# Router logits moved into the normalisation stage, unread products added on TensorE, gate and scatter steps renumbered

## The edit

`layer_norm_stage` gets the router of layers 1 and 2: the logits of a group are made right behind the turning of the next one, all in one bank, and VectorE copies them once at the end. The eight logits jobs leave the attention stages, and the gate's pieces and the scatters take earlier steps. `keep_running` issues products of the identity with itself, 512 columns wide, that nobody reads: 5 ahead of the transposes of each normalisation, 5 in the route stage of layer 0, 4 in each quantised block. In the quantised blocks the orders on TensorE and VectorE change too.

```diff
+def keep_running(nc, k, into, times):
+    for _ in range(times):
+        nc.tensor.matmul(k.psum[into][:, :], k.ident[:, :], k.ident[:, :].unsqueeze(1).to_broadcast([P, CT, P]), start=True, stop=True)
...
@@ layer_norm_stage
+                if router is not None:
+                    sp.dma_start(router[0], router[1]).then_inc(s.router_loaded, 16)
...
+                if router is not None:
+                    dve.wait_ge(s.logits_made, 1)
+                    nc.vector.tensor_copy(k.gate[:, :, :].rearrange("p t e -> p (t e)"), bank(k, 2)[:, 0:TILES * L1_E]).then_inc(s.logits_saved, 1)
...
+                def logits(g):
+                    if g == 0:
+                        pe.wait_ge(s.router_loaded, 16)
+                    pe.wait_ge(s.group_saved, g + 1)
+                    for t in range(CT * g, CT * (g + 1)):
+                        last = nc.tensor.matmul(bank(k, 2)[:, L1_E * t:L1_E * (t + 1)], k.xnT[:, P * t:P * (t + 1)], router[0], start=True, stop=True)
+                    return last
...
+                keep_running(nc, k, 7, 5)
                 for g in range(CHUNKS):
...
                     last.then_inc(s.group_turned, 1)
+                    if router is not None and g >= 1:
+                        logits(g - 1)
+                if router is not None:
+                    logits(CHUNKS - 1).then_inc(s.logits_made, 1)
@@ route_stage, TensorE
                 last.then_inc(s.turned, 1)
+                pe.wait_ge(s.dve_step, 2 + 2 * TILES - 14)
+                keep_running(nc, k, 7, 5)
@@ gates
-TAYLOR_GATE = Names(logits=(2, 3, 4, 5), centre=6, exp=7, share=8, compare_0=9, ... finish=17, renormalise=18)
-NARROW_GATE = Names(logits=(4, 5, 6, 8), centre=9, exp=10, share=10, compare_0=12, ... finish=22, renormalise=24)
+TAYLOR_GATE = Names(centre=2, exp=2, share=3, compare_0=4, ... finish=12, renormalise=13)
+NARROW_GATE = Names(centre=4, exp=5, share=6, compare_0=8, ... finish=18, renormalise=20)
@@ narrow_attention_stage, GpSimd
-    SEND_FROM = 12
+    SEND_FROM, PER_TURN = 11, 3
...
-                        for t in range(4):
-                            if t == 2:
-                                pool.wait_ge(s.scores_ready, 2 * m - 1)
-                            send_rows(nc, k, w, s, 4 * (m - SEND_FROM) + t)
+                        for t in range(PER_TURN):
+                            pool.wait_ge(s.scores_ready, 2 * m - 2 + t)
+                            send_rows(nc, k, w, s, PER_TURN * (m - SEND_FROM) + t)
@@ quantised_ffn_stage, TensorE
                     turn(u + 1)
+                    keep_running(nc, k, u % CHUNKS, 4)
                     second(u)
                     turn(u + 2)
                     second(u + 1)
+                    more(then)
                     turn(u + 3)
-                    more(then)
+                    second(u + 2)
                     more(then + 1)
-                    second(u + 2)
                     second(u + 3)
@@ quantised_ffn_stage, VectorE
                     add_bias(then)
+                    statistics(then)
+                    add_back(u + 2)
                     add_bias(then + 1)
-                    statistics(then)
                     statistics(then + 1)
                     moments(2 * blk + 2)
-                    add_back(u + 2)
                     add_back(u + 3)
```

More of the change, by code:

```diff
@@ L103, in wait, with layer_norm_stage @@
         self.engine.wait_ge(self.sem, self.n)
+def keep_running(nc, k, into, times):
+    for _ in range(times):
+        nc.tensor.matmul(k.psum[into][:, :], k.ident[:, :], k.ident[:, :].unsqueeze(1).to_broadcast([P, CT, P]), start=True, stop=True)
 def bank(k, i):
     return k.psum[i]
-def layer_norm_stage(nc, k, loads=(), first=None):
-    with signals(nc, "x_loaded", "weights_loaded", "dve_step", "moments_ready", "rstd_ready", "tile_normed", "group_turned", "group_saved") as s:
+def layer_norm_stage(nc, k, loads=(), first=None, router=None):
+    with signals(nc, "x_loaded", "weights_loaded", "dve_step", "moments_ready", "rstd_ready", "tile_normed", "group_turned", "group_saved", "router_loaded", "logits_made", "logits_saved") as s:
         with nc.Block() as block:
@@ L923, in slot_finish @@
     nc.vector.tensor_scalar(k.slot[:, :, :], k.slot_float[:, :, :], -1.0, float(SLOTS - 1), ALU.add, ALU.min).then_inc(s.slots_found, 1)
[L926 to L929, removed]
+TAYLOR_GATE = Names(centre=2, exp=2, share=3, compare_0=4, compare_1=5, mark_0=6, mark_1=7, top=7, pick=8, count=8, counted=9, tiles=10,
+                    places=11, finish=12, renormalise=13)
+NARROW_GATE = Names(centre=4, exp=5, share=6, compare_0=8, compare_1=9, mark_0=10, mark_1=12, top=12, pick=13, count=13, counted=14, tiles=16,
+                    places=17, finish=18, renormalise=20)
 def gate_at_step(nc, k, w, dve, s, step, g, at, renormalise):
@@ L976, in narrow_jobs @@
         early[g + 11].append(("y_turn", q, 0))
-    for i in range(CHUNKS):
-        late[NARROW_GATE.logits[i]].append(("logits", 0, i))
     late[NARROW_GATE.count].append(("counts", 0, 0))
@@ L1062, in _ @@
                     if m >= SEND_FROM:
-                        for t in range(4):
-                            if t == 2:
-                                pool.wait_ge(s.scores_ready, 2 * m - 1)
-                            send_rows(nc, k, w, s, 4 * (m - SEND_FROM) + t)
[L1067 to L1070, removed]
+                        for t in range(PER_TURN):
+                            pool.wait_ge(s.scores_ready, 2 * m - 2 + t)
+                            send_rows(nc, k, w, s, PER_TURN * (m - SEND_FROM) + t)
+                sent = PER_TURN * (2 * BATCH - SEND_FROM)
+                for i in range(2 * TILES - sent):
+                    g = N - V_AFTER + i // 2
+                    if i % 2 == 0:
+                        pool.wait_ge(s.weighed, g - V_AFTER + 1)
+                    else:
+                        pool.wait_ge(s.turned_ready, g - T_AFTER + 1)
+                    send_rows(nc, k, w, s, sent + i)
             @block.sync
@@ L1084, in do @@
                     tokens = slice(SEQ * q, SEQ * (q + 1))
[L1085 to L1089, removed]
+                    if what == "counts":
                         pe.wait_ge(s.marked, 2)
@@ L1219, in do @@
                     wait_made(dve, job)
-                    if what == "logits":
-                        ins = nc.vector.tensor_copy(k.gate[:, CT * i:CT * (i + 1), :].rearrange("p t e -> p (t e)"), jb[:, 0:CT * L1_E])
-                    elif what == "counts":
+                    if what == "counts":
                         ins = nc.vector.tensor_copy(k.count_parts[:, :], jb[:, 0:2 * P])
@@ L1284, in _ @@
                         do(job)
-                    if g == NARROW_GATE.centre:
-                        wait_saved(dve, ("logits", 0, CHUNKS - 1))
                     if g == NARROW_GATE.counted:
@@ L1309, in taylor_jobs @@
         slots[0][QUADS * q + 6].insert(0, ("output", q, 0))
-    for i in range(CHUNKS):
-        slots[2][TAYLOR_GATE.logits[i]].append(("logits", 0, i))
     slots[2][TAYLOR_GATE.count].append(("counts", 0, 0))
@@ L1604, in _ @@
                         do(job)
-                    if g == TAYLOR_GATE.centre:
-                        wait_saved(dve, ("logits", 0, CHUNKS - 1))
                     if g == TAYLOR_GATE.counted:
@@ L2468, in layer1 @@
             (w.w_q[:, :], "w_q1"), (w.w_k[:, :], "w_k1"), (w.w_k_enc[:, :], "w_k_enc1"), (w.w_v[:, :], "w_v1"), (w.w_v_enc[:, :], "w_v_enc1"),
-            (w.w_out[:, :, :], "w_out1"), (w.router[:, :], "router1"), (w.causal[:, :], "causal"), (k.counting[:, :], "counting"), (k.routing[:, :], "routing"))]
-        layer_norm_stage(nc, k, loads)
+            (w.w_out[:, :, :], "w_out1"), (w.causal[:, :], "causal"), (k.counting[:, :], "counting"), (k.routing[:, :], "routing"))]
+        layer_norm_stage(nc, k, loads, router=(w.router[:, :], d["router1"]))
         taylor_attention_stage(nc, k, w)
@@ L2485, in layer2 @@
         w.expert_loads = ((w.up[:, :], "up2"), (w.down[:, :], "down2"))
-        loads = [(w.w_rot[:, :, :], d["w_rot"]), (w.w_v[:, :], d["w_v2"]), (w.wo[:, :], d["wo2"]), (w.obias[:, :], d["obias2"].partition_broadcast(P)), (w.head_rows[:, :], d["head_rows"]),
-                 (w.router[:, :], d["router2"])]
-        layer_norm_stage(nc, k, loads)
+        loads = [(w.w_rot[:, :, :], d["w_rot"]), (w.w_v[:, :], d["w_v2"]), (w.wo[:, :], d["wo2"]), (w.obias[:, :], d["obias2"].partition_broadcast(P)), (w.head_rows[:, :], d["head_rows"])]
+        layer_norm_stage(nc, k, loads, router=(w.router[:, :], d["router2"]))
         narrow_attention_stage(nc, k, w)
```

## The program it belongs to

```python
xn = _layernorm(x)
x = x + _L1_attn_ref(xn, ...) + _L1_ffn_ref(xn, ...)   # Taylor attention; 8 experts, top 2, gated
xn = _layernorm(x)
x = x + _L2_attn_ref(xn, ...) + _L2_ffn_ref(xn, ...)   # 16 heads of 8; 8 experts, top 2, relu
...
# the experts of layers 1 and 2 are chosen by
scores = softmax(xf @ w_router.T); weights, indices = top_k(scores, 2)
# layer 3, feed-forward part: three quantised blocks
for blk in range(3):
    y = _qlora_linear(h, ...)            # first linear
    y = gelu(_layernorm(y, gamma, beta))
    h = _qlora_linear(y, ...) + h        # second linear
```

## Baseline

| what | value |
|---|---|
| time, median of 3 | 1812.61 us |
| profiled execution | 1813.31 us, its span 1811.5 us |
| TensorE (PE) busy | 1552.7 us, 86% of the span |
| VectorE (DVE) busy | 1184.3 us, 65% |
| ScalarE (ACT) busy | 1002.3 us, 55% |
| GpSimd (POOL) busy | 374.9 us, 21% |
| normalisation of layer 1 | about 744 to 755 us of the span |
| quantised blocks | about 1735 to 1811 us |

### Profiler output for the unedited kernel

How to read it: one execution, slowest core, us unless ns; L and a number is a source line. 1 busy time by engine, 2 the same in 40 slices (tenths; PEclk the granted TensorE clock), 3 DMA queues, 4 the chain that set the end, 5 groups by cost and what they waited for, 6 DMA issues and landing times. The chain is left out here.

```text
span 1811.5 us, 31848 instructions
## 1 busy us (share of the span) xinstructions
PE 1552.7 (86%) x10886; PEld 1086.3 (60%) x10886; DVE 1184.3 (65%) x3112; ACT 1002.3 (55%) x2683; POOL 374.9 (21%) x386
## 2 busy tenths in 40 slices
PE   3799999949999999699999987588879947999964
PEld 2577777616666667477777765355546722555643
DVE  5699998647777777544555433768743358999953
ACT  2488887606666666444445433133343427888934
POOL 1100000000000000100022235321442410888810
PEclk9899999959999999889999999799999968999987
DMA  4000000040000000300000022300011130333300
GB/s 139 1 1 1 2 1 1 1 138 1 1 1 1 1 1 1 109 1 1 1 16 16 19 63 79 131 2 1 18 37 58 45 87 21 85 87 86 93 7 23
DMA packets 43979, 62.48 MB, mean 34 GB/s; under 512 B 7576, under 2 KB 29920, under 8 KB 43008
## 3 DMA queue, kind: packets, MB, share of 16 engines
q1 hardware_dynamic: 39280, 51.08, 9.4%
q0 software_dynamic: 4544, 9.38, 1.4%
HBM read 49.88 MB, written 15.75 MB: 36 GB/s over the span
## 5 line engine op out<-in xcount | busy, mean ns | idle before, releaser
L567 ACT ACTIVATE probs<-psum_all,pair_negmax 128x256 f32<-128x256 f32 x512 | 235.8, 473 | 159.2 <-DVE pair_negmax L666 87.1
L2107 POOL TENSOR_TENSOR weighted<-state,c_all 128x512 f32<-128x512 f32 x128 | 163.7, 1299 | 78.1 <-DVE state L2117 61.5
L666 DVE TENSOR_REDUCE pair_negmax<-psum_all 128x2 f32<-128x512 f32 x192 | 123.6, 685 | 67.7 <-PE psum_all L482 67.7
L2117 DVE TENSOR_TENSOR_SCAN state<-decay,psum_all 128x512 f32<-128x512 f32 x128 | 148.9, 1199 | 14.3 <-PE psum_all L2035 11.4
L692 DVE TENSOR_SCALAR probs<-probs,pair_recip 128x256 f32<-128x256 f32 x512 | 146.1, 349 | 4.5
L482 PE MATMUL psum_all<-keys,queryT 64*128 64x256 f32 x1024 | 144.6, 402 | 2.7 <-ACT probs L567 2.7
L578 ACT ACTIVATE probsT<-psum_all 128x512 f32<-128x512 f32 x256 | 140.0, 611 | 0.7 <-PE psum_all L493 0.5
L507 PE MATMUL psum_all<-probsT,values 128*64 128x256 f32 x1024 | 138.8, 392 | 0.0
L493 PE MATMUL psum_all<-ident,probs 128*128 128x128 f32 x1024 | 133.1, 273 | 2.8 <-ACT probsT L578 1.9
L493 PEld LDWEIGHTS psum_all<-ident,probs 128*128 128x128 f32 x1024 | 119.1, 141 | 18.1 <-issue 4.4
L482 PEld LDWEIGHTS psum_all<-keys,queryT 64*128 64x128 f32 x1024 | 92.7, 190 | 54.7 <-issue 46.6
(11 more groups left out here) (370 smaller groups left out, 3209.4 us busy)
## 6 DMA issues: line engine op xcount, KB each, us to landing
c_all<-c_rows SPq DMA_DIRECT2D x64, 256.0 KB, 3.3
slots<-slot_fill_dram SPq DMA_DIRECT2D x2, 2535.0 KB, 14.4
ring<-slots SPq DMA_DIRECT2D x18, 260.0 KB, 3.1
keys<-found SPq DMA_DIRECT2D x16, 256.0 KB, 4.8
up<-up_dram SPq DMA_DIRECT2D x1, 2048.0 KB, 7.9
down<-down_dram SPq DMA_DIRECT2D x1, 2048.0 KB, 13.3
up<-up_dram SPq DMA_DIRECT2D x1, 1408.0 KB, 6.3
found<-values,dest POOLq DMA_INDIRECT x78, 2.2
```

What stands on the lines that cost most here:

```text
L567: nc.scalar.activation(k.probs[:, 2 * (u % PAIR_BUF) + j, t, :], k.psum[score_bank(u, j)][:, SEQ * t:SEQ * (t + 1)], ACT.Exp, bias=k.pair_ ...
L666: nc.vector.reduce_max(k.pair_negmax[:, u % 2, SUB * j:SUB * (j + 1)], src, AXX, negate=True).then_inc(s.negmax_ready, 1)
L2107: nc.gpsimd.tensor_tensor(w.weighted[:, u % RING, :], w.state[:, u % RING, :], w.c_all[:, u // L3_DC % C_RING, :], ALU.mult)\
L2117: nc.vector.tensor_tensor_scan(w.state[:, u % RING, :], w.decay[:, u % L3_RING, :, :].rearrange("p b n -> p (b n)"), k.psum[u % PARTS_RING ...
```

## Expected

TensorE was taken to pace the attention stages, alternating with VectorE and ScalarE in normalisations and quantised blocks. Terms: -12 + 6 - 1 - 1 - 3 - 7 = -18, about 1795 us, 8 in 10 between 1784 and 1807.

## Measured

Faster: a run takes 1.6% less time than it did.

| | before | after |
|---|---|---|
| time, median | 1811.78 us (4 runs, 1809.83 to 1814.61) | 1780.97 us (4 runs, 1777.14 to 1787.10) |
| ratio | | 0.9841, 95% interval 0.9822 to 0.9859 |
| profiled span | 1811.5 us | 1780.2 us |
| TensorE busy | 1552.7 us | 1575.2 us, with 74 records of the unread products |
| VectorE, ScalarE busy | 1184.3, 1002.3 us | 1183.5, 1002.4 us |

The change is 1.6% faster; the forecast was 1795 us with 1784 as its lower end, so the gain was 31 us where 18 were forecast. VectorE and ScalarE do the same work in a shorter span. In nine and seven later runs beside the experiments the kernel before had medians of 1808.8 and 1808.6 us, so that a careful figure for the gain is 28 us.

The account below looks back on a forecast made before the run.

Parts of the forecast that it names:

- The logits jobs in the attention stages: Attention of layers 1 and 2: taking out four jobs saves 5 to 6 us in layer 2, as much or more in layer 1: -12.
- the price of a job in layer 1: Layer 1's attention: a job saves as much as layer 2's about 1.4 us net, or a little more.
- The cost of the same logits in the normalisations: Normalisations of layers 1 and 2: 4.2 us of matmuls return, transposes paced by VectorE, about 2.8 us each end: +6.
- The quantised blocks: Quantised blocks: products shorten half-clock work about 1.5 us in each of three blocks, new order helps two transitions: -7.
- The order term: Quantised blocks: new order starts the later two first linears earlier, about 1 to 2 us in each of two transitions.
- The route stage: Route stage of layer 0: unread products should warm TensorE for the next attention: -3 us.
- Layer 3: Layer 3's normalisation: five products delay the first transpose by 3 to 4 us, full clock returns 4 to 5: -1.
- The gate's steps and the scatters: Attention stages: the gate's pieces only move and the scatters end where they ended: 0 us.
- The way to the other side: Half-clock products delay each normalisation 4 us, route stage and blocks 2 to 3 each: 1815 us; chance of slower 0.05.

## Review

### Why the gain was larger than predicted

The forecast was a gain of 18 us. Between the undisturbed trace of the kernel before (span 1807.1 us) and the changed kernel's (1780.2 us) lie 26.9 us: 18.4 in the two attention stages, 10.1 in the quantised blocks and 3.8 behind the route stage, less 4.3 in the normalisations of layers 1 and 2 and 1.1 in all the rest. The direction of the large terms was right. Two terms were mis-sized. The base was also too high: the forecast of 1795 us started from 1812.61 us, and 16 later runs of the same kernel had medians of 1808.8 and 1808.6. That is about 4 of the 14 us between 1795 and 1781.

- **The logits jobs in the attention stages: forecast 12 us, measured 18.4.** These jobs are the four groups of narrow matmuls in each attention stage that make the router's logits. Their removal is the main cause of the outcome, the largest term of the gain and 6.4 of the 9 us missed. The two stages went from 301.5 to 291.1 and from 203.0 to 195.0 us. With the logits moved into the normalisations and nothing else changed they last 288.7 and 195.0 us, and with everything else changed but the logits left in place 304.9 and 201.9 us. Over all traces layer 1 takes 287.7 to 291.1 us without the jobs and 300.5 to 304.9 with them, layer 2 195.0 to 197.7 and 201.9 to 203.0 (the disturbed trace left out). So the removal of the jobs makes nearly all of this gain, and not the unread products or the scatters. The step that failed was the price of a job in layer 1: it was taken from layer 2, by the job's own 1.06 us and its wait of 0.78 us, and called "as much or a little more". In layer 2 this price holds: 1.5 us a job in three steps, 6 us for the four, where 5 to 6 were forecast; the other 2 us of the 8.0 are a stretch at half clock ahead of the first job, which also comes in traces without the jobs. In layer 1 the granted clock fell to 0.5 within 0.8 to 2.5 us behind the start of nearly every job (11 of 12 in the three traces that hold them, and never in these steps in the five traces without) and made what followed take up to twice as long. Steps 2 to 6 of layer 1's attention took 56.5 us with the jobs and 41.9 with only the logits moved. Of these 14.7 us, 7.2 are the four jobs at 1.8 us each, and the other half comes with the clock; steps 0 and 1 gave 1.8 us back. The row of granted clocks in the profile before shows dips there in tenths; a look at those steps would have shown them. Whether the narrow matmuls or the short waits ahead of them bring the clock down was not isolated.
- **The cost of the same logits in the normalisations: forecast 6 us for both, measured 4.3** (13.6 to 15.9 and 12.2 to 14.2 us). The size is about right, but the forecast took the matmuls at the full clock as given. Without the five products ahead of the transposes both stages take 19.4 us, 13 us more than before in all, and the whole kernel 1786.84 instead of 1780.97 us. There TensorE idles for 6.3 us and then works 10.5 us at a granted clock of 0.50. So the products are worth about 6 us in the whole time, where the forecast gave them 1 us in layer 2 and none in layer 1.
- **The quantised blocks: forecast 7 us, measured 10.1** (67.5 to 57.4 us). About 4.5 of the 7 us were given to the products and the rest to the new orders. With the products taken out again the stretch takes 61.3 us: the orders alone give 6.2 us and the products on top of them 3.9. The order term was mis-sized. The first linears of the last two chunks took 3.48 us in one piece at the half clock; now one of them comes earlier, between second linears, and the last takes 1.16 us. How much of the 6.2 us is the order itself and how much the clock, which went from 0.70 to 0.78 with it, was not separated.
- **The route stage: forecast 3 us, measured 3.8**, and 7.7 us in three other kernels with the same code in this stretch. No row stood behind the 3 us. With the products ahead the clock was full from 380 to 382 us on, where without them it was half until 406 to 409 us. In the changed kernel's trace it fell again at 391 us for 13.7 us; in the three others it did not. Nothing in the code of this stretch sets the two apart, so the closeness to 3 us is luck.
- **Layer 3: forecast 1 us of gain, none measured.** The clock rose (0.61 to 0.89 in the windows behind the first transposes), but the stretch of 262 us did not shorten: 261.2 to 262.8 us in four traces with products ahead, 261.4 and 261.5 in two kernels without them, 262.0 and 262.1 in the kernel before.
- **The gate's steps and the scatters: forecast 0, and close to it.** With the old scatters put back the kernel took 1780.92 us. The gate's new steps were not undone by themselves; against the kernel with only the logits moved, steps 2 to 22 of layer 1 are 0.9 us longer and steps 7 to 30 of layer 2 0.3 us shorter.

In the whole time, the move of the logits with its cost in the normalisations is worth 8.6 us alone (1808.83 to 1800.24) and 11.1 us on top of all the rest (1792.11 to 1780.97), where 6 net were forecast; all the rest without it is worth 16.5 us (1808.57 to 1792.11), where 12 were forecast. The two alone add up to 25 of the 28 us. The other 3 us need both: without the logits in the normalisations the products there have no such matmuls to speed up. This reading fits the 19.4 us without the products, but was not tested by itself.

The way to the other side, products at the half clock that hold up every stage, did not come: in layer 3 five of them took 7.25 us, and the first transpose followed 7.1 us behind the stage's first instruction, where it was 6.3 us in the kernel before.

One reading was nearly a wrong cause. The first trace of the kernel before shows eight steps of layer 2's attention 5.6 us longer than any other trace, with scatters running through them. Putting the scatters back changed nothing, and a second profile of the unchanged kernel did not have those 5.6 us.

Of the clock the Trainium skill, page "TensorE: Matmul & The Clock Gate", section "What's actually happening", says that the array runs at half rate by default and that activity releases it. The trace agrees in part. The clock stood at 0.60 while TensorE idled for 6.3 us, and in layer 3 it was 0.89 with products ahead; but it stayed at 0.50 through 10.5 us in which TensorE was busy for 10.36 with transposes and 8-column matmuls, so not every activity released it. The section "HAM oscillation — how this bites in real kernels" of that page puts repeated falls down to long waits between pieces of work. In layer 1 the trace shows falls without long waits: busy for 43.59 of 47.30 us, no wait ahead of a matmul longer than 0.8 us, and still 0.82 on average. There the measurement decides, and what stood ahead of the falls was a wait of 0.78 us and a group of 8-column matmuls.

### What to carry to other kernels

A small job on TensorE, in a stage that TensorE bounds, costs its own time and what the clock does behind it, here 1.5 us in layer 2 and up to 3.4 us a step in layer 1: compare the granted clock of the steps with and without the job before pricing it. When such narrow matmuls are gathered in a stage where TensorE idles first, unread wide products in that idle time can pay for themselves, here about 6 us in the whole time for twenty of them. Profile the unchanged kernel twice before a stretch of a few microseconds in one trace is explained by anything: the same code differed here by 1 to 4 us in a stretch, with the granted clock.

### What the runs showed of the hardware

- TensorE's clock stayed at half (granted 0.50) through 10.5 us in which it was busy for 10.36 us with transposes and with matmuls of 8 columns.
- In layer 1's attention the clock fell to half within 0.8 to 2.5 us behind the start of 11 of 12 groups of such matmuls, each time while TensorE stayed busy; in layer 2's attention it fell behind none of 12 groups of the same kind. A wait of 0.78 us stood ahead of the groups in both. What sets the two apart was not isolated.
- The same code of a stretch got different clocks in different traces: behind the route stage's products the clock fell again for 13.7 us in two of five traces, and the stretch took 379.8 instead of 375.8 us.
- In one of two traces of the same kernel eight steps with scatters took 50.0 instead of 44.4 us; VectorE and ScalarE began up to about 1.5 us after the work they waited for had ended. The cause stays open.
